# A first attention of 2048 small per-token attentions, rewritten from elementwise products into matmuls over groups of eight tokens

## The chip, the cores and the metric

The kernel runs on one core of one Trainium2 chip. The core has TensorE (PE, with its weight loads listed as PEld), VectorE (DVE), ScalarE (ACT), GpSimd (POOL) and SyncE (SP, which issues the transfers). The metric is the device time of one execution in microseconds (us), the median of the runs; lower is better.

## The reference, cut to what matters

Two layers follow each other, each an attention and a feed-forward block with a residual and a layer norm. Only the first attention is changed. For it `x` and `ctx_1024` have the shape (8, 256, 256), and every one of the 2048 tokens is an attention of its own: its 256 numbers are 16 heads of 16, and the heads of the token attend to each other under a causal mask.

```python
qh = q.reshape(B, S, 16, 16); kh = k.reshape(B, S, 16, 16); vh = v.reshape(B, S, 16, 16)
scores = jnp.einsum('bsqd,bskd->bsqk', qh, kh) / math.sqrt(16)
scores = jnp.where(jnp.tril(jnp.ones((16, 16), dtype=bool)), scores, -1e18)
attn = jax.nn.softmax(scores, axis=-1)
out = jnp.einsum('bsqk,bskd->bsqd', attn, vh)
...
x = x + _L0_xattn_ref(_layernorm(x, axis=-1), ctx_1024, ctx_1024)
x = x + _L0_ffn_ref(_layernorm(x, axis=-1), L0_ffn_w_gate, L0_ffn_w_up, L0_ffn_w_down)
```

The feed-forward block quantizes with one scale over all tokens, so it starts only when every token's first attention is done. The second attention is an ordinary one over 256 tokens and 16 heads.

## The kernel before

Tokens lie on the 128 partitions, so there are T = 16 tiles of 128 tokens with 256 numbers each (`X`). The first attention goes tile by tile through all five engines. For a tile ScalarE normalises the queries (`z_tile`, L714). VectorE multiplies every query head with every key head that the mask lets through, 160 pairs of 16 numbers per token, in four instructions (`products`, L1038). TensorE sums the 16 products of a pair: sixteen f32 matmuls with the identity as weights add up 160 columns (`sum_products`, L1578). ScalarE unpacks the sums (L725), VectorE takes the row maximum and subtracts it (L1064, L1072), ScalarE exponentiates (L733), VectorE sums and inverts (L1087, L1099), and GpSimd scales the weights (L500). GpSimd and VectorE multiply the weights with the values (`weighted`, L212) and add pairs of them (`add_pairs`, L223), TensorE sums again with the identity (L1594), and ScalarE writes the tile back (`keep`, L738). In between VectorE rounds the feed-forward weights to 4 bits (L1057 to L1093), in one of 16 chunks per step. TensorE turns all weights at the end (`turn_weights`, L1564), and ScalarE copies them out of PSUM (L762).

Around this work: the constants (identity, mask) are built on GpSimd at the start (L459 to L486), TensorE waits for them (`const_ready`). SP issues all loads from one queue. When the last tile is written, VectorE takes the statistics of the next layer norm (`norm_stats(3)`, first instruction L981) and normalises (L1005), and the feed-forward block begins.

The second attention stands in this kernel already in the form that the change gives to the first. Queries and keys are split into three bf16 parts (high, rest and mid, low), laid six deep beside each other and turned by TensorE with a bf16 identity (`parts`, L1708), and copied from PSUM by ScalarE and VectorE (`turned_copy`, L453). One bf16 matmul over 96 rows then gives nearly f32 scores (L1749). VectorE takes the negated row maxima (L1346), TensorE turns them (L1783), and the scores are made again, transposed (L1761), with the maximum added by a second matmul with selector rows (L1763). ScalarE exponentiates (L892), and f32 matmuls with 32 weight columns weigh the values, four of them beside each other in the array (L1775). Every engine's instructions stand in an order written by hand.

Of the kernel before, what the change touches and what calls it, by code (L numbers as in the profile page):

```python
# [8 lines left out]
BF16 = mybir.dt.bfloat16  # L9
# [7 lines left out]
P = 128  # L17
EPS = 1e-5
MASKED = -1e18

# [54 lines left out]
def build(nc, A, out):  # L75
# [16 lines left out]
    with es:  # L92
# [15 lines left out]
        causal = small[:, 0:H * H]  # L108
# [6 lines left out]
        z = [sb(f"z{i}", [P, D]) for i in range(2)]  # L115
# [15 lines left out]
        const_ready = sem("const_ready")  # L131
# [18 lines left out]
        QR = 4  # L150
        NB = H // QR
        PAIRS = [QR * QR * b * (b + 1) // 2 for b in range(NB + 1)]
        C = arena[:, 0:T * D].rearrange("p (t d) -> p t d", t=T)
        a0 = T * D
        prod, prod2 = [], []
        for k in range(2):
            n = HD * PAIRS[NB]
            prod.append(arena[:, a0:a0 + n].rearrange("p (j d) -> p j d", d=HD))
            a0 += n
        for k in range(2):  # L160
            prod2.append(arena[:, a0:a0 + H * D].rearrange("p (k j) -> p k j", k=H))
            a0 += H * D
# [12 lines left out]
        sraw, sm = [[small[:, H * H * (1 + 2 * a + k):H * H * (2 + 2 * a + k)].rearrange("p (q k) -> p q k", q=H)  # L175
                     for k in range(2)] for a in range(2)]
        rmax = sb("rmax", [P, H])
        rsum = sb("rsum", [P, H])
        rinv = sb("rinv", [P, 2, H])
        shift = sb("shift", [P, T])  # L180
        shift_ready = sem("shift_ready")
        z0_done = sem("z0_done")
        prod_done = sem("prod_done")
        sum_done = sem("sum_done")
        raw_done = sem("raw_done")
        less_max_ready = sem("less_max_ready")
        exp_ready = sem("exp_ready")
        rinv_done = sem("rinv_done")
        p_ready = sem("p_ready")
        pool_product = sem("pool_product")  # L190
        pv_pool = sem("pv_pool")
        pv_dve = sem("pv_dve")
        total_done = sem("total_done")
        x1_done = sem("x1_done")
        bn_ready = sem("bn_ready")

        def valid(t):

            return not isinstance(t, int) or 0 <= t < T

        def pairs(par, b):

            return prod[par][:, PAIRS[b]:PAIRS[b + 1], :].rearrange("p (q k) d -> p q k d", q=QR)

        def ctx_tile(t, nk):
            return C[:, ds(t, 1), 0:HD * nk].rearrange("p a (k d) -> p (a k) d", d=HD)

# [1718 lines left out]
```

## Time and profile before

| what | us |
|---|---|
| median of 3 runs (901.17 to 907.95) | 901.35 |
| the profiled execution's own time | 907.02 |
| span of the profiled execution, first to last instruction | 905.2 |
| TensorE busy in the span | 710.5 (78%) |
| VectorE busy | 596.8 (66%) |
| ScalarE busy | 322.1 (36%) |
| GpSimd busy | 296.5 (33%) |

The profile is of one execution. Its mean granted TensorE clock was 0.892 of full speed. The trace is read by stages, since each stage has another limit: the first attention comes first, then the feed-forward block, the second attention, and the experts. Matmuls are pipelined, so the time of one matmul in a row is longer than its distance from the next; the distances of starts in a timeline give the pace.

### The profile page before, as it was taken

To read this page: it belongs to the slowest core of one execution; us is meant where nothing else is said; L and a number is where in the kernel's file an instruction comes from. 1 tells how busy PE (TensorE), PEld (TensorE's weight loads), DVE (VectorE), ACT (ScalarE), POOL (GpSimd) and SP (SyncE) were. 2 spreads that over 40 slices of the span, in tenths; PEclk is the share of its full clock that TensorE was granted. 3 is DMA by queue.
4 is the path that set the end of the run, shared out by engine and by line. 5 is a ranking of instruction groups with operands and counts; after the bars stand their busy time and mean duration, and the time that the engine had idled before them with its cause. 6 is when DMAs were issued, how large, how long until landed. Compare 5 with 4: busy or idle time off the path is not lost.

```text
span 905.2 us, 13370 instructions
## 1 busy us (share of the span) xinstructions
PE 710.5 (78%) x4102; PEld 517.2 (57%) x4103; DVE 596.8 (66%) x1145; ACT 322.1 (36%) x556; POOL 296.5 (33%) x269
## 2 busy tenths in 40 slices
PE   3999999997799830009967989988998796379996
PEld 3788887876344310008755767766676473247674
DVE  7799999989533993784535776686677642523332
ACT  1211111114545884213333654655654532012221
POOL 3576667763001993950001001001001000034442
PEclk9999999998899975558977999999999975579998
DMA  9200000000000000000092000000000024022320
GB/s 309 63 1 0 0 0 0 0 0 1 0 0 0 0 1 0 0 0 0 1 351 67 13 2 13 12 0 12 0 0 23 16 102 163 23 74 87 98 85 18
DMA packets 24255, 34.76 MB, mean 38 GB/s; under 512 B 2014, under 2 KB 19680, under 8 KB 23968
## 3 DMA queue, kind: packets, MB, share of 16 engines
q1 hardware_dynamic: 21280, 26.23, 8.6%
q0 software_dynamic: 2944, 8.13, 3.0%
q8 instruction: 17, 0.28, 0.1%
q14 instruction: 14, 0.11, 0.0%
HBM read 27.80 MB, written 7.47 MB: 39 GB/s over the span
## 4 chain that ended last, share of the span: by engine, by line
PE 47%; DVE 30%; issue 11%; POOL 5%; ACT 4%; DMA 2%; DVEq 1%; SPq 0%; POOLq 0%; ACTq 0%
DVE arena L1038 7%; PE PS L1633 7%; PE PS L1654 5%; PE PS L1859 5%; PE PS L1874 4%; PE PS L1775 4%; PE PS L1693 3%; DVE negm L1346 3%; PE PS L1578 3%; PE PS L1761 2%; PE PS L1749 2%; PE PS L1763 2%; DVE arena L212 2%; PE PS L1723 2%; POOL sig L534 1%
## 5 line engine op out<-in xcount | busy, mean ns | idle before, releaser
L1578 PE MATMUL PS<-arena,ident 128*128 128x160 f32 x512 | 141.5, 447 | 0.0
L1578 PEld LDWEIGHTS PS<-arena,ident 128*128 128x128 f32 x512 | 106.2, 211 | 29.4
L1654 PE MATMUL PS<-wspace,work 128*128 128x256 f32 x192 | 44.3, 396 | 80.4 <-DVE work L1247 80.4
L1346 DVE TENSOR_REDUCE negm<-PS 128x2 f32<-128x512 f32 x128 | 86.6, 685 | 14.9 <-PE PS L1749 14.4
L1633 PE MATMUL PS<-zT,wspace 128*128 (+1 forms) x192 | 87.5, 608 | 8.2 <-ACT arena L789 4.2
L1038 DVE TENSOR_TENSOR arena<-z,arena 128x256 f32<-128x256 f32 (+1 forms) x64 | 90.6, 1475 | 0.7 <-ACT z L714 0.7
L1654 PEld LDWEIGHTS PS<-wspace,work 128*128 128x128 f32 x192 | 38.3, 200 | 86.9 <-DVE work L1247 81.2
L212 POOL TENSOR_TENSOR arena<-small,arena 128x768 f32<-128x768 f32 (+1 forms) x32 | 72.5, 2286 | 3.5 <-POOL small L500 3.4
L576 POOL CAST zT<-wspace 128x1536 bf16<-128x1536 f32 x7 | 10.3, 1467 | 188.5 <-DVE wspace L1293 188.5
L1633 PEld LDWEIGHTS PS<-zT,wspace 128*128 128x128 f32 x192 | 36.0, 193 | 59.1 <-issue 41.8
L1761 PE MATMUL PS<-arena 96*128 96x256 bf16 x256 | 66.6, 285 | 2.3 <-ACT sig L892 1.8
L1763 PE MATMUL PS<-sig,select_row 96*128 96x256 bf16 x256 | 66.3, 284 | 0.0
L892 ACT ACTIVATE pt_more<-PS 128x512 f32<-128x512 f32 x64 | 38.2, 597 | 61.1 <-PE PS L1763 60.2
L609 POOL DMA_INDIRECT arena<-rows_zx,row_src x23 | 22.6, 984 | 111.2 <-DVE row_src L1511 104.5
L1749 PE MATMUL PS<-arena 96*128 96x256 bf16 x256 | 50.5, 281 | 10.7 <-DVE negm L1346 8.5
L1154 DVE TENSOR_REDUCE amax<-arena (+1 forms) x48 | 32.7, 680 | 33.8 <-ACT arena L789 33.8
L223 POOL TENSOR_TENSOR arena<-arena 128x384 f32<-128x384 f32 (+1 forms) x32 | 47.8, 1513 | 1.3
L1859 PE MATMUL PS<-arena,work 128*128 x92 | 45.2, 615 | 0.6 <-ACT work L953 0.6
L725 ACT ACTIVATE small<-PS 128x16 f32<-128x16 f32 (+1 forms) x64 | 7.9, 209 | 105.8 <-PE PS L1578 105.8
L1874 PE MATMUL PS<-arena,wspace 128*128 x184 | 43.6, 380 | 0.8 <-ACT wspace L958 0.8
L1594 PEld LDWEIGHTS PS<-arena,ident 128*128 128x128 f32 x256 | 41.7, 201 | 3.1
L1708 PE MATMUL PS<-identb,zT 128*96 128x128 bf16 x512 | 39.0, 224 | 5.5 <-DVE zT L1341 3.8
(238 smaller groups left out, 1455.0 us busy)
## 6 DMA issues: line engine op xcount, KB each, us to landing
arena<-in_L_ffn_W_dram SPq DMA_DIRECT2D x2, 4096.0 KB, 21.2
X<-in_x_dram SPq DMA_DIRECT2D x4, 512.0 KB, 8.5
arena<-in_ctx_dram SPq DMA_DIRECT2D x4, 512.0 KB, 9.4
rows_zx<-X SPq DMA_DIRECT2D x4, 512.0 KB, 3.7
rows_zx<-zT SPq DMA_DIRECT2D x4, 512.0 KB, 3.0
arena<-in_L_ffn_b_dram SPq DMA_DIRECT2D x1, 2048.0 KB, 6.9
sig<-in_ctx_dram SPq DMA_DIRECT2D x4, 256.0 KB, 2.8
work<-in_ctx_dram SPq DMA_DIRECT2D x4, 256.0 KB, 2.8
```

The costliest lines, as they stand in the source:

```text
L212: ins = eng.tensor_tensor(prod2[par][:, 0:nk, QR * HD * b:QR * HD * (b + 1)].rearrange("p k (q d) -> p k q d", q=QR), sm[par][:, QR * b:QR ...
L223: ins = eng.tensor_tensor(v[:, :, 0, :], v[:, :, 0, :], v[:, :, 1, :], ALU.add)
L1038: ins = dve.tensor_tensor(pairs(par, b), zt[:, QR * b:QR * b + QR, :].unsqueeze(2).broadcast_to((P, QR, nk, HD)), ctx_tile(t, nk).unsqueez ...
L1346: dve.tensor_reduce(negm[:, :, h], s_bank[h % 2], AX.X, ALU.max, negate=True).then_inc(max_done, 1)
L1578: ins = pe.matmul(PS[:, par, 0:PAIRS[NB]], ident[:], prod[par][:, :, d], start=False, stop=(d == HD - 1))
L1633: ins = pe.matmul(PS[:, f, :], wT[:, k, P * f:P * f + P], zT[:, k, ds(cc * CH, CH)], start=(k == 0), stop=(k == KD - 1))
L1654: ins = pe.matmul(PS[:, 6 + par, 0:D], ok[par][:, f, :], downT[:, f, :], start=(f == 0), stop=(f == KF - 1))
L1749: ins = pe.matmul(s_bank[h % 2][:, q, :], stackT[par][0][:, h, P * q:P * q + P], stackT[par][1][:, h, :], start=True, stop=True)
L1761: pe.matmul(st_bank[h % 2][:, k, :], stackT[par][1][:, h, P * k:P * k + P], stackT[par][0][:, h, :], start=True, stop=False)
L1763: ins = pe.matmul(st_bank[h % 2][:, k, :], select_row[:, h, :], negT[h // LAG % 2], start=False, stop=True)
L1859: ins = pe.matmul(PS[:, 2 + par, :], ezT[par][:, k, :], W1[:, ds(e * KD + k, 1), :].rearrange("p a f -> p (a f)"), start=(k == 0), stop=(k ...
L1874: ins = pe.matmul(PS[:, 6 + par, 0:D], hT[par][:, f, :], W2[:, ds(e * K1 + f, 1), :].rearrange("p a d -> p (a d)"), start=(f == 0), stop=( ...
```

## The change

It rewrites the first attention and moves the weight work.

The 2048 tokens are taken as NS = 4 stacks of 4 tiles. For each tile the queries (o = 1) and the keys (o = 0) make a unit, 32 units in all: the tile is split into bf16 parts (`high`, `rest`, `mid`, `low`), TensorE turns it in 16 transposes (`prepare`), and ScalarE and VectorE copy one half each (96 rows of 1024, `take_half0`, `take_half1`) into stacks in which eight tokens times 16 heads are 128 columns. Below the 96 rows lie 25 rows of mask, loaded once by four transfers (`mask_in`), so that every contraction is over 121 rows (`ROWS`). A group of eight tokens is then one 128x128 score matmul, of which the 16x16 blocks on the diagonal count. A block is four groups (one of each tile of the stack), and 64 blocks (`NBLK`) follow each other. For block i the loops of the engines run, each in its own order:

- TensorE: `scores(i)`, 4 bf16 matmuls; `scores_less_max(i-5)`, 8; every fourth block `turn_max` (one transpose) and `values0` (16 matmuls with 32 columns); at the blocks in `UNIT_AT` (8 of 16 in blocks 0 to 47) `prepare` for the next stack; at `WEIGHTS_AT` (blocks 48 to 64) `turn_weights`; at `BACK_AT` `turn_back` (4 f32 transposes); `weigh0(i-7)`, 4 f32 matmuls with 32 weight columns, one in each quarter of the array.
- VectorE: `row_max0(i)`; `take_half1`; every fourth block `max_parts0` and `take_turned`; `rest_of` and, for queries, `low`; statistics of x in blocks 0 to 8; the scales of the weights in blocks 9 to 13; `take_back` (reciprocal, product, sum into `X`) and `bn`.
- ScalarE: `exp(i-5)`, every fourth block `take_values` and `take_out`; `take_half0`; `z_of` and `high0` for queries; `copy_weights`.
- GpSimd: `key_parts0` (two copies, two subtractions), `query_mid`, and from stack 2 on one of 8 chunks of the rounding of the weights (`weight_chunk`, four instructions).

The eight units of the first stack are made ahead of the loop, each with buffers of its own (`FIRST_UNITS`, `START`). The identity is built by VectorE from a ramp instead of by GpSimd; GpSimd builds the mask patterns, VectorE spreads them (`mask_src`, `select_row`). The loads are put in another order: ctx ahead of x, the feed-forward weights between the second and third quarter.

```diff
-            pe.wait_ge(const_ready, 1)
...
+            def scores(b):
+                sn, par, j = where(b)
+                if j == 0:
+                    pe.wait_ge(half0_ready, 8 * (sn + 1))
+                    pe.wait_ge(half1_ready, 8 * (sn + 1))
+                if b == 0:
+                    pe.wait_ge(mask_in, 16 * 4)
+                wait(pe, a_max, b - 1)
...
+                for c in range(NC):
+                    ins = pe.matmul(PS[:, b % 2, P * c:P * c + P], group(qst[par], c, j), group(kst[par], c, j),
+                                    start=True, stop=True)
...
+            def weigh0(b):
...
+                for c in range(NC):
+                    ins = pe.matmul(PS[QB * c:QB * c + QB, 4 + m % 2, P * (b % 4):P * (b % 4) + P],
+                                    val[m % 2][:, 4 * (b % 4) + c, :], prob[b % 4][:, P * c:P * c + P],
+                                    start=True, stop=True)
...
+            for i in range(NBLK + PV_LAG):
+                if i < NBLK:
+                    scores(i)
+                if 0 <= i - S2_LAG < NBLK:
+                    scores_less_max(i - S2_LAG)
+                if i % 4 == 0 and 4 <= i <= NBLK:
+                    turn_max(i // 4 - 1)
+                if i % 4 == 3 and i < NBLK:
+                    values0(i // 4)
+                if i in UNIT_AT:
+                    prepare(UNIT_AT[i])
+                if i in WEIGHTS_AT:
+                    turn_weights(WEIGHTS_AT[i])
+                if i in BACK_AT:
+                    turn_back(*BACK_AT[i])
+                if i >= PV_LAG:
+                    weigh0(i - PV_LAG)
+            for qq in range(4):
+                turn_back(NS - 1, qq)
...
+            def take_half1(u):
...
+                dve.tensor_copy(half_stack(u, 1), half_psum(u, 1)).then_inc(half1_ready, 1)
+            def row_max0(b):
...
+                dve.tensor_reduce(neg0[:, m % 2, 4 * k:4 * k + 4], PS[:, b % 2, :].rearrange("p (c k) -> p c k", c=NC),
+                                  AX.X, ALU.max, negate=True).then_inc(a_max, 1)
...
+            low(3)
+            dve.wait_ge(pat_ready, 2)
+            for o in range(2):
+                dve.tensor_copy(mask_src[o]...).then_inc(mask_ready, 1)
+            dve.tensor_copy(select_row[:], ...).then_inc(select_ready, 1)
...
+            first_norm(2, 4, 8)
+            for u in (3, 5, 7):
+                take_half1(u)
```

## Rows read from the trace of the kernel before

**Rows 1.** Busy time by stretch: PE, PEld, DVE, ACT, POOL, granted clock, DMA share
```profile
100.00:150.00 50.00, 49.98 (x218) 40.17 (x217) 49.99 (x77) 6.65 (x28) 35.59 (x22) 1.00 0.00 0
```
**Rows 2.** Timeline, start and length, at the end of the first attention
```profile
218.56 0.19 DVE L981 TENSOR_TENSOR mean<-stats 128x16 f32<-128x16 f32 x1
```
**Rows 3.** Instruction groups of the first 232 us: busy us, mean ns
```profile
L1578 PE MATMUL PS<-arena,ident 128*128 128x160 f32 x512 | 141.5, 447 | 0.0
L1038 DVE TENSOR_TENSOR arena<-z,arena 128x256 f32<-128x256 f32 (+1 forms) x64 | 90.6, 1475 | 0.7 <-ACT z L714 0.7
```
**Rows 4.** Timeline of the start
```profile
4.49 1.41 DVE L1020 BATCH_NORM_STATS2 stats<-X 128x6 f32<-128x256 f32 x4 [3.00 <-DMA X<-in_x_dram]
8.07 0.16 DVE L1022 SCALAR_TENSOR_TENSOR shift<-mean,rstd 128x4 f32<-128x4 f32 x1
13.14 0.28 POOL L462 TENSOR_SCALAR_AFFINE_SELECT ident<-ident 128x128 f32<-128x128 f32 x1 [11.88 <-issue]
14.45 0.90 PE L1576 MATMUL PS<-small,ident 128*128 128x160 f32 x2 [14.45 <-POOL magic L469]
```
**Rows 5.** Instruction groups of one round of the second attention, shapes apart
```profile
L1346 DVE TENSOR_REDUCE negm<-PS 128x2 f32<-128x512 f32 x16 | 10.8, 686 | 1.1 <-PE PS L1749 1.0
L892 ACT ACTIVATE pt_more<-PS 128x512 f32<-128x512 f32 x8 | 4.8, 597 | 7.4 <-PE PS L1763 7.3
L453 ACT COPY arena<-PS 96x1024 bf16<-96x1024 bf16 x4 | 4.0, 1003 | 1.8 <-PE PS L1708 1.8
L453 DVE COPY arena<-PS 96x1024 bf16<-96x1024 bf16 x4 | 2.7, 682 | 1.2 <-PE PS L1708 1.2
L875 ACT CAST zT<-wspace 128x768 bf16<-128x768 f32 x2 | 1.7, 831 | 3.7 <-DVE wspace L1293 3.7
L580 POOL CAST zT<-wspace 128x1024 bf16<-128x1024 f32 x2 | 2.1, 1040 | 8.5 <-DVE wspace L1335 8.5
L1308 DVE TENSOR_TENSOR work<-PS,den 128x256 f32<-128x256 f32 x2 | 0.8, 424 | 0.1
```
**Rows 6.** Instruction groups of the first 232 us, other small operations
```profile
L500 POOL TENSOR_TENSOR small<-small,rinv 128x256 f32<-128x256 f32 x16 | 10.2, 640 | 46.7 <-DVE rinv L1099 46.7
L1046 DVE BATCH_NORM_STATS2 stats<-X (+1 forms) x16 | 6.0, 374 | 0.0
L1125 DVE TENSOR_REDUCE amax<-arena 128x1 f32<-128x1024 f32 x4 | 4.9, 1220 | 0.1
```
**Rows 7.** Timeline of TensorE in the second attention: distances of starts give the pace
```profile
564.54 0.61 PE L1708 MATMUL PS<-identb,zT 128*96 128x128 bf16 x8
564.99 0.38 PE L1749 MATMUL PS<-arena 96*128 96x256 bf16 x2
...
569.44 1.07 PE L1775 MATMUL PS<-pt_more,wspace 128*32 128x256 f32 x16
570.44 0.28 PE L1761 MATMUL PS<-arena 96*128 96x256 bf16 x1
...
577.92 0.47 PEld L1672 LDWEIGHTS PS<-ident,sig 128*128 128x128 f32 x4
```
**Rows 8.** Busy time by stretch and granted clock in the second attention
```profile
470.00:473.30 3.30, 2.82 (x25) 2.47 (x25) 1.96 (x3) 1.01 (x1) 0.00 (x0) 0.50 1.10 348
473.40:476.80 3.40, 2.30 (x36) 2.00 (x36) 1.37 (x2) 1.93 (x3) 0.00 (x0) 1.00 1.10 348
558.00:591.00 33.00, 29.43 (x286) 22.78 (x285) 23.76 (x50) 17.82 (x28) 2.49 (x3) 1.00 0.03 9
736.30:739.60 3.30, 3.19 (x30) 2.88 (x29) 1.19 (x3) 2.17 (x4) 0.00 (x0) 1.00 0.00 0
740.00:748.00 8.00, 7.53 (x38) 6.52 (x37) 2.59 (x8) 2.37 (x4) 0.00 (x0) 0.50 0.19 66
```
**Rows 9.** Timeline: the same VectorE instruction with GpSimd busy and with GpSimd idle
```profile
205.77 1.70 DVE L1076 TENSOR_TENSOR arena<-arena 128x288 f32<-128x288 f32 x1
...
214.41 0.46 DVE L1076 TENSOR_TENSOR arena<-arena 128x288 f32<-128x288 f32 x1
```

More of the change, by code:

```diff
@@ L19 @@
 MASKED = -1e18
+BIG = 1e18
 class Count:
@@ L188, in build @@
[L188 to L206, printed above, removed]
@@ L515, in all_max @@
+            for u in range(FIRST_UNITS, 8 * NS):
+                if u % 2 == 0:
+                    key_parts0(u)
+                else:
+                    query_mid(u)
+                    if u // 2 >= 8:
+                        weight_chunk(u // 2 - 8)
             def all_max(k, slot):
@@ new lines, in _ @@
+            for u in (0, 2, 4, 6):
+                high0(u)
+            first_deviation(1, 0, 4)
+            mid0(0)
+            mid0(2)
+            z_of(1)
+            high0(1)
+            mid0(4)
+            mid0(6)
+            z_of(3)
+            high0(3)
+            take_half0(0)
+            z_of(5)
+            high0(5)
+            take_half0(2)
+            z_of(7)
+            high0(7)
+            for u in (4, 6, 1):
+                take_half0(u)
+            first_deviation(2, 4, 8)
@@ new lines, in turn_max, with values0 @@
+            def turn_max(m):
+                pe.wait_ge(a_neg, m + 1)
+                pe.transpose(NEGB0, nst0[:, m % 2, :], identb[:]).then_inc(a_turned, 1)
+            def values0(m):
+                bank_free(BANK6, "values", m)
+                for k in range(4):
+                    sn, par, j = where(4 * m + k)
+                    for c in range(NC):
+                        ins = pe.matmul(PS[:, 6, QB * (4 * k + c):QB * (4 * k + c) + QB], group(kst[par], c, j),
+                                        comb[0:ROWS, :], start=True, stop=True)
+                ins.then_inc(v_done, 1)
@@ new lines, in scores_less_max @@
+            def scores_less_max(b):
+                sn, par, j = where(b)
+                m = b // 4
+                wait(pe, a_exp, b - 1)
+                if b % 4 == 0:
+                    pe.wait_ge(a_negt, m + 1)
+                for c in range(NC):
+                    dst = PS[:, 2 + b % 2, P * c:P * c + P]
+                    pe.matmul(dst, group(kst[par], c, j), group(qst[par], c, j), start=True, stop=False)
+                    ins = pe.matmul(dst, select_row[:, 4 * (b % 4) + c, :], negt0[:, m % 2, :], start=False, stop=True)
+                ins.then_inc(a_second, 1)
@@ L1617, in _ @@
+            for qq in range(4):
+                turn_back(NS - 1, qq)
             for t in range(T):
```

709 lines of the change are left out of this document (439 added, 270 removed).

## The prediction, as it was made before the changed kernel ran

> **What bounds the kernel now.** I read the busy time by stretch first, to find the limit of the stage that is changed. From 40 to 200 us VectorE and TensorE have no idle time: between 100 and 150 us VectorE is busy 49.99 of 50.00 us and TensorE 49.98 [rows 1]. The groups of instructions say with what: 64 products of 1475 ns are 90.6 us of VectorE, and 512 identity matmuls are 141.5 us of TensorE [rows 3]. The timeline gives the end: the statistics of the next layer norm start at 218.56 us [rows 2], and as the quantized block needs all tokens, nothing later can start earlier. So the question is when that instruction runs in the changed kernel. What follows it is the same code; its own path is VectorE's statistics and normalising, and I take it as moved and unchanged. The weight turning that overlaps it today moves ahead of it, which shortens nothing that VectorE sets.
>
> The second attention is a worked example of the new form, so its round of 33 us is the next view: TensorE is busy 29.43 of it and VectorE 23.76, at the full clock [rows 8]. The groups of this round and the starts in TensorE's timeline give the prices [rows 5, 7].
>
> **Prices.** TensorE: eight bf16 transposes start 0.45 us ahead of what follows, 56 ns for a weight load and 128 columns [rows 7]. I take that for the new pairs of 128 columns too. Sixteen tiled f32 instructions of 256 columns take 1.00 us until the next matmul starts [rows 7]; the new `weigh0` has eight of 128 columns, a quarter of the streaming, but the whole change-over, and I take 0.45 us (bounds 0.25, in proportion, and 0.50, half). A block is then 12 pairs, 0.67 us, a `weigh0`, 0.45, and a quarter of `values0`, 16 pairs by four, 0.22: 1.34 us. A unit adds 16 pairs, 0.90 us; a `turn_back` or a weight group four f32 transposes, 0.47 us by their weight loads [rows 7].
>
> VectorE: `row_max0` is 0.686 us [rows 5]. `take_half1` has no row: 1024 bf16 values out of PSUM took 0.682 us where the source was contiguous [rows 5], the new source steps by 128 values, and 1024 f32 values took 1.22 us [rows 6]; those are the bounds, and I take 1.2, because the fast row is the only one under 1.2 for 1024 values and the new source lacks what sets it apart. `rest_of` and `low` are 0.42 us each and a `take_back` 1.2 us in three instructions (by 0.424 for 256 values, with gaps) [rows 5]; statistics of a tile 0.37 us [rows 6]; the small operations behind four tiles of statistics 2.3 us (4.49 + 1.41 = 5.90 to 8.07 + 0.16) [rows 4].
>
> ScalarE: 0.60 us for an exponential, a take of values or outputs, or a weight group; 1.0 for `take_half0`; 0.83 for `high0` [rows 5]. GpSimd: two-source operations 0.64 us for 256 values [rows 6], one-source 1.04 us for 1024 [rows 5]. `key_parts0` is 0.78 + 0.64 + 0.52 + 0.64 and gaps, 2.8 us; `query_mid` 0.52; a weight chunk of 576 values 2 x 1.44 + 2 x 0.6 = 4.1 us.
>
> **Start.** Today GpSimd's first select runs at 13.14 us after 11.88 us in which it waits for nothing shown, and TensorE waits for it until 14.45 [rows 4]. The identity on VectorE takes this off the path for the keys: its some 16 tiny instructions end by about 4 us, while the first quarter lands. The mask pattern still comes from GpSimd: five selects and the comb put `pat_ready` at some 16 us and `query_mid` of the first query at 17, and VectorE's `low(1)` waits for it. Walking VectorE's list: two `rest_of` and the first norm end at 10.4 us; `low`, `rest_of` and one `take_half1` at 15.6; the wait to 17; one `take_half1`, `rest_of`, `low` to 19.5; three spreading copies (2048 values; 1.1 to 2.4 us each by 1.22 for 1024) to 24; four halves and the rest to 29; the second `first_norm` to 32.6; three halves to 36. ScalarE waits for the same norm and ends at 34.5. The mask's four transfers, 1.6 MB, can start once their source is spread, at 22 us, and have 14 us, which I take to be enough. So `scores(0)` runs at about 36 us (33 with fast copies, 39 with slow ones).
>
> **The loop, by engine and stack.** Blocks 0 to 15, VectorE: 16 x 0.686 = 11.0, 8 halves 9.6, max parts and turned maxima 2.2, rest and low 3.4, statistics 2.9, a norm with its trip to ScalarE 4.4, weight scales 4 x 1.37 and 0.6, 6.1: 39.6, with gaps 42 us. TensorE needs 16 x 1.34 + 8 x 0.90 = 28.6, so VectorE sets 42.
>
> Blocks 16 to 31: VectorE 26.2 and gaps, TensorE 28.6, ScalarE 9.6 + 4.8 + 8.0 + 5.8 = 28.2, GpSimd 4 x (2.8 + 0.52 + 4.1) = 29.7. Four engines nearly level, each in a fixed order: 35 us. The GpSimd column counts, because VectorE's two-source instructions stop while GpSimd's run: L1076 took 1.70 us with it busy and 0.46 without [rows 9]. That adds about 0.35 us to each of 12 instructions.
>
> Blocks 32 to 47: VectorE adds four `take_back` and four statistics, 6.3, to 26.2, with gaps 2.5 and that stop 4: 39 us. Blocks 48 to 63, no units: TensorE 16 x 1.34 + 4 x 0.47 + 12 x 0.47 = 29, with waits 32 us. Tail: seven blocks of lag 8.3, the last take 1.3, four turned quarters at 1.35 and four statistics 1.6: 16.6 us.
>
> The sum is 36 + 42 + 35 + 39 + 32 + 16.6 = 200.6 us against 218.56 [rows 2], 18 us less. The profiled execution took 907.02 us, so 889; the median of the runs shown lies 5.67 lower, at 901.35, so I forecast 883.
>
> **Rivals.**
>
> A. The clock. The new block has 0.67 us of full 128-column work in some 2.3 us; the rest of TensorE's time is transposes, 32-column work and waits. In the last round of the second attention the clock was 2.4 GHz from 736.3 to 739.6, with eight-column matmuls and transposes for more than half of its busy 3.19 us, and fell to 1.2 GHz for 740 to 748 though TensorE was busy 7.53 of 8.00 us [rows 8]. Against it: in the steady rounds with about as many transposes it stayed full for 33 us, and it rose at 473.4 after a stretch, 470.0 to 473.3, that held bf16 transposes alone [rows 8]. The Trainium skill (TensorE: Matmul & The Clock Gate, Part 4: PE-mode transpose) says that transposes do not count as TensorE being busy; the rise at 473.4 goes against that here, and if the page held, this rival would be the likeliest. At 1.2 GHz every price doubles: 2.5 us a block and 1.7 us a unit, 3.4 us a block over all. A slow block costs 1.1 us; the gain is gone after 17 of 64 and the kernel is over 1% slower after 25; all 64 give 883 + 69 = 952. This is the side on which I am wrong if the sign is wrong. Chance 0.20.
>
> B. Dearer pairs, or waits between the engines. If a weight load is not hidden under 128 columns, a pair costs up to the 0.12 us that one of four f32 weight loads of 128 columns takes [rows 7]; TensorE then needs 53 us in each of the first three stacks and 46 in the last, 57 more than above: 940. A quarter of that, or a tenth more waits in every stack, is 895 to 900, no change. The Trainium skill (TensorE: Matmul & The Clock Gate, Back-to-back issue gap) gives about 81 ns for a sustained pair at 128 columns; as an estimate from that page the sum would be 897. For this rival speaks that the row of 56 ns has weights of 96 columns, the new pairs of 128; against it, that the row hides those whole [rows 7]. Chance 0.19.
>
> C. Faster copies. If `take_half1` runs at 0.68 us, 32 of them save 16 us, of which the start and the VectorE-bound stacks keep 12: 871. Chance 0.08.
>
> **How the numbers follow.** The forecast itself has 0.53, with its own range from 866 (halves and waits at their lower bounds) to 892. Forecast and C make faster by over 1%, 0.61; B is within 1%, 0.19; A is slower, 0.20. One per cent, 9 us, is about what a measurement of this kernel can tell from no change. The range that leaves out 2 in 10 goes from 864, below C's middle, to 920, which takes in B and the mildest part of A.
>
> **What would show it.** In the changed profile: `scores` first at 33 to 39 us; VectorE's statistics L981's successor at about 200 us; stacks of 42, 35, 39 and 32 us by the first `row_max0` of each; `take_half1` at 1.2 us; 56 ns between score matmuls; a granted clock of 1.00 in most stretches between 45 and 185 us. I am wrong if the clock is 0.50 in whole stacks, if TensorE has no idle time in blocks 0 to 15, or if GpSimd's `key_parts0` are what TensorE waits for.

## The result, and the profile after

The changed kernel takes 893.95 us (median of 20 runs, 888.35 to 903.18) against 902.29 us for the kernel before on the same chip (20 runs, 899.86 to 907.95). The ratio is 0.990, with a 95% interval from 0.988 to 0.993: 8.3 us or 1% faster, where 883 us, 2%, was forecast. The profiled execution took 891.42 us.

The timeline of the changed kernel (start, length, engine, line, what, and in brackets the idle time before it with its releaser) shows the end of the attention, the start, and one wait that the prediction does not have:

```profile
21.76 5.06 SPq L749 DMA_DIRECT2D arena<-work  x4
40.92 1.01 PE L1824 MATMUL PS<-arena 121*128 121x128 bf16 x8 [12.63 <-DMA arena<-work]
45.69 0.24 POOL L579 IOTA zero<- 128x128 f32 x1 [19.04 <-DMA rows_zx<-zero]
46.07 0.82 POOL L611 CAST wspace<-zT 128x768 bf16<-128x768 f32 x1
209.95 0.18 DVE L1135 TENSOR_TENSOR mean<-stats 128x16 f32<-128x16 f32 x1
```

The last row answers to [rows 2]: the next norm's statistics start at 209.95 us instead of 218.56, 8.6 us earlier. That is the gain of the medians, 8.3 us, within what a trace can tell; 18 us were forecast, to 200.6. (The two profiled executions differ by 15.6 us; where the other 7 us come from is shown at the first run below.) The second row is `scores(0)`: TensorE has been idle for 12.63 us, waiting for the mask's four transfers (L749), which were issued at 21.76. The third is GpSimd, idle for 19.04 us, waiting for the transfer of the zero rows before it may split the first key unit of the second stack (L611).

The busy time by stack (PE, PEld, DVE, ACT, POOL, granted clock, DMA share, GB/s), each from the first `row_max0` of one stack to that of the next, and the last to the statistics, has to be held against 42, 35, 39 and 32 + 16.6 = 48.6 us:

```profile
41.55:87.51 45.96, 30.24 (x423) 24.82 (x422) 36.57 (x70) 25.30 (x36) 16.58 (x27) 0.78 0.04 13
87.51:125.12 37.61, 30.29 (x520) 24.46 (x518) 26.47 (x45) 25.70 (x41) 28.38 (x36) 0.95 0.01 2
125.12:167.20 42.08, 32.26 (x536) 26.38 (x534) 33.20 (x62) 25.63 (x41) 26.15 (x33) 0.96 0.01 2
167.20:209.95 42.75, 37.68 (x581) 29.74 (x578) 29.89 (x79) 25.33 (x46) 0.00 (x0) 0.99 0.01 2
```

So 9.35 us are missing: +5.55 in the start (41.55 against 36, of which 0.6 is the step from `scores(0)` to the first `row_max0`), +3.96, +2.61 and +3.08 in three stacks, -5.85 in the last. [rows 1] had two engines without idle time; here no engine is full in the first three stacks. In the first, VectorE is idle for 9.4 of 46 us, TensorE for 15.7.

The groups of instructions from 30 to 210 us give the prices and the waits ahead of them:

```profile
L1222 DVE TENSOR_REDUCE neg<-PS 128x4 f32<-128x512 f32 x64 | 43.7, 683 | 18.1 <-PE PS L1824 18.0
L1217 DVE COPY arena<-PS 96x1024 bf16<-96x1024 bf16 x27 | 32.8, 1219 | 19.6 <-PE PS L1804 19.6
L863 ACT COPY arena<-PS 96x1024 bf16<-96x1024 bf16 x27 | 27.0, 1006 | 13.8 <-PE PS L1804 13.7
L1804 PE MATMUL PS<-identb,wspace 128*96 128x128 bf16 x384 | 29.7, 238 | 15.5 <-DVE wspace L1208 10.3 <-ACT work L875 4.7 <-POOL wspace L617 0.4
```

The prices hold: `row_max0` 683 ns (forecast 686), `take_half1` 1219 (1.2 us), `take_half0` 1006 (1.0). What was not priced stands behind the second bar: `prepare` (L1804) waits 10.3 us for VectorE's `low` (L1208), and both halves' copies wait for `prepare`.

### The profile page after: what moved, and what is told of

Same layout as the page of the kernel before. It is cut to its first block, busy times and chain, and to the rows that moved or that the text cites. A ratio compares the mean times of both kernels' runs of the same rounds, so it can differ in the third digit from the quotient of the medians.

```text
span 889.7 us, 15873 instructions
## 1 busy us (share of the span) xinstructions
PE 646.6 (73%) x5398; PEld 467.9 (53%) x5399; DVE 547.1 (61%) x1126; ACT 408.0 (46%) x616; POOL 235.6 (26%) x289
## 4 chain that ended last, share of the span: by engine, by line
PE 51%; DVE 21%; issue 11%; ACT 7%; POOL 6%; SPq 2%; DMA 1%; DVEq 1%; POOLq 0%; ACTq 0%
PE PS L1944 5%; PE PS L1923 5%; PE PS L2148 5%; PE PS L2163 4%; DVE negm L1552 4%; PE PS L1983 4%; PE PS L2065 3%; PE PS L1804 3%; PE PS L2051 2%; PE PS L2039 2%; PE PS L2013 2%; PE PS L2053 2%; PE PS L1862 2%; PE PS L1824 2%; POOL sig L647 2%
## 5 line engine op out<-in xcount | busy, mean ns | idle before, releaser
L2051 PE MATMUL PS<-arena 96*128 96x256 bf16 x256 | 64.8, 279 | 2.6 <-ACT sig L1046 1.8
L2053 PE MATMUL PS<-sig,select_row 96*128 96x256 bf16 x256 | 64.5, 278 | 0.0
L689 POOL CAST zT<-wspace 128x1536 bf16<-128x1536 f32 x7 | 10.3, 1468 | 188.9 <-DVE wspace L1499 188.9
L869 ACT ACTIVATE sig<-PS 128x512 f32<-128x512 f32 x64 | 38.3, 598 | 42.5 <-PE PS L1851 42.2
L2039 PE MATMUL PS<-arena 96*128 96x256 bf16 x256 | 49.8, 278 | 10.7 <-DVE negm L1552 8.5
L1804 PE MATMUL PS<-identb,wspace 128*96 128x128 bf16 x448 | 35.5, 242 | 29.1 <-DVE wspace L1208 24.0
L1222 DVE TENSOR_REDUCE neg<-PS 128x4 f32<-128x512 f32 x64 | 43.7, 683 | 18.1 <-PE PS L1824 18.0
L1217 DVE COPY arena<-PS 96x1024 bf16<-96x1024 bf16 x32 | 38.8, 1218 | 19.6 <-PE PS L1804 19.6
L1804 PEld LDWEIGHTS PS<-identb,wspace 128*96 128x96 bf16 x448 | 31.8, 141 | 31.3 <-DVE wspace L1208 16.9
L1824 PE MATMUL PS<-arena 121*128 121x128 bf16 x256 | 27.4, 236 | 25.4 <-DMA arena<-work 12.6
L943 ACT ACTIVATE arena<-PS,qs 128x512 f32 (+1 forms) x48 | 32.6, 679 | 27.0 <-PE PS L1923 25.0
L989 ACT ACTIVATE work<-arena,magic,qs 128x768 f32 (+1 forms) x16 | 16.1, 1025 | 60.0 <-DVE qs L1350 37.4
```

The costliest lines, as they stand in the source:

```text
L1217: dve.tensor_copy(half_stack(u, 1), half_psum(u, 1)).then_inc(half1_ready, 1)
L1222: dve.tensor_reduce(neg0[:, m % 2, 4 * k:4 * k + 4], PS[:, b % 2, :].rearrange("p (c k) -> p c k", c=NC), AX.X, ALU.max, negate=True).then ...
L1804: ins = pe.transpose(bank[:, P * h:P * h + P], part_buf[slot(u)][:, 8 * half + h].rearrange("p a d -> p (a d)"), identb[:])
L1824: ins = pe.matmul(PS[:, b % 2, P * c:P * c + P], group(qst[par], c, j), group(kst[par], c, j), start=True, stop=True)
L2039: ins = pe.matmul(s_bank[h % 2][:, q, :], stackT[par][0][:, h, P * q:P * q + P], stackT[par][1][:, h, :], start=True, stop=True)
L2051: pe.matmul(st_bank[h % 2][:, k, :], stackT[par][1][:, h, P * k:P * k + P], stackT[par][0][:, h, :], start=True, stop=False)
```

## The experiments

How far a single trace repeats bears on all that follows, so it comes first.

**The changed kernel once more.**

> The changed kernel once more, for how far one execution's trace repeats. If the stacks' times are the kernel's: scores(0) within 0.5 us of 40.92, norm_stats(4) within 1 us of 209.95, and what lies behind it within 2 us of 679.8. If single executions scatter by several us, differences of 1 to 2 us between the traces of other runs say nothing.

893.45 us (12 runs). Its timeline:

```profile
41.52 1.01 PE L1824 MATMUL PS<-arena 121*128 121x128 bf16 x8 [13.22 <-DMA arena<-work]
212.31 0.19 DVE L1135 TENSOR_TENSOR mean<-stats 128x16 f32<-128x16 f32 x1
```

It scatters more than expected: 0.6 us at `scores(0)`, 2.4 us at the statistics. Differences of up to 2.4 us between two traces therefore decide nothing below. Behind the statistics the profiled executions of all changed versions take between 676.3 and 686.4 us for the same code; the medians carry that scatter too. Most of it arises in one place, the last round of the second attention. These rows are the 50 us that begin 500 us behind the statistics, in the kernel before and in the first trace of the changed one:

```profile
718.56:768.56 50.00, 41.19 (x264) 29.23 (x262) 20.52 (x60) 16.43 (x28) 0.00 (x0) 0.67 0.33 123
709.95:759.95 50.00, 37.23 (x280) 27.24 (x278) 22.54 (x68) 17.49 (x30) 0.00 (x0) 0.81 0.38 138
```

Up to there VectorE's norm statistics and reciprocals come at the same distance from the statistics in both traces, within 0.3 us. In these 50 us the kernel before, at a granted clock of 0.67 instead of 0.81, falls 7 us behind. The two traces of changed versions that take over 686 us have 0.67 there, too.

**The masks' wait split in two.** The first stacks' wait covers two transfers, the other two are waited for at block 16.

```diff
-                    pe.wait_ge(mask_in, 16 * 4)
+                    pe.wait_ge(mask_in[0], 16 * 2)
+                if b == NJ:
+                    pe.wait_ge(mask_in[1], 16 * 2)
```

> Edit: TensorE's first scores wait only for the two mask transfers of the first pair of stacks; the other two are waited for at block 16. Theory M (the four transfers of 400 KB run one after another, so the first two land near 31 us): scores(0) starts when the last half is copied, 34.5 us instead of 40.92. What is then late is GpSimd, which still waits until 45.6 us for the zero rows, so that prepare(8) stays at 49 us: of the 6.4 us only 2 to 4 are left at block 16, median 890 to 892 against 894 for the changed kernel. Rival S (the four share the queues and land together): scores(0) stays at 40.9 us and the time at 894. Rival P (the zero rows' wait is hidden by the blocks): all 6.4 us are left, 887.5.

895.43 us. The timeline:

```profile
36.14 1.01 PE L1826 MATMUL PS<-arena 121*128 121x128 bf16 x8 [6.19 <-DVE arena L1217]
47.19 0.24 POOL L579 IOTA zero<- 128x128 f32 x1 [19.09 <-DMA rows_zx<-zero]
50.62 1.62 PE L1804 MATMUL PS<-identb,wspace 128*96 128x128 bf16 x13 [6.71 <-POOL wspace L617]
213.07 0.18 DVE L1135 TENSOR_TENSOR mean<-stats 128x16 f32<-128x16 f32 x1
```

Theory M holds for the start: `scores(0)` runs at 36.14 us and now waits for VectorE's last half, as forecast. Nothing is left of it at the end, less than M expected: GpSimd still waits for the zero rows, `prepare` (the third row) waits 6.71 us for the key parts behind them, and from 45 to 50 us VectorE, ScalarE and TensorE do nothing at all. The first stack takes 54.0 us instead of 46.0.

**GpSimd's wait moved.** The wait for the zero rows and the three iotas behind it go behind GpSimd's loop over the units.

```diff
-            pool.wait_ge(zero_out, 16)
-            pool.iota(iota_r, ...)
...
                         weight_chunk(u // 2 - 8)
+            pool.wait_ge(zero_out, 16)
+            pool.iota(iota_r, ...)
```

> Edit: GpSimd's wait for the zero rows and the three iotas behind it are moved behind its loop of key parts and weight chunks. Theory Z (the wait holds up the second stack): key_parts0(8) runs at 27 to 30 us instead of 46.1, prepare(8) in its place of block 5 at about 46.5 us instead of 49.1, scores(16) 2 to 3 us earlier than 86, median 891 to 892. Rival V (VectorE and the rounds of blocks set the pace): prepare(8) earlier, but scores(16) moves by under 1 us, median 893 to 894.

894.29 us, statistics at 208.40 us, 1.6 us earlier than in the first trace of the changed kernel and 3.9 than in the second. The median shows no gain, and the first `row_max0` of block 16 moves by 0.6 us against the first trace: rival V. `scores(0)`, at 41.18 us, still waits for the masks, and the key parts that are now early (27 us) have nothing to hurry.

**Both.**

> Both edits, that of the masks and that of GpSimd's wait. Theory M with Z: scores(0) at 34.5 us, scores(16) near 78 us, norm_stats(4) near 201.5 us instead of 209.95, median 885 to 886, which is what the prediction had less its undersized stacks. Rival S: as the wait alone, 891 to 894. Rival G (given back: the second and third stacks are held by the inputs of their units or by a slower clock): norm_stats(4) gains under 5 us, 889 to 890.

886.21 us, ratio to the kernel before 0.981 (0.976 to 0.987). `scores(0)` at 35.41 us, statistics at 203.75, 6.2 us earlier than in the first trace of the changed kernel and 8.6 than in the second. Each edit alone gives nothing in the median, both together 7 to 8 us: the two waits end within 5 us of each other and cover each other. That is theory M with Z, 2 us short of its 201.5. The stacks are 45.25, 37.55 and 42.18 us, as they were; the gain is the start's.

**The identity back on GpSimd.** One part of the change undone.

```diff
+            g.mark(pool.memset(ident[:], 0.0))
+            g.wait()
+            g.mark(pool.affine_select(out=ident[:], in_=ident[:], ...))
+            g.wait()
+            pool.tensor_copy(identb[:], ident[:]).then_inc(ident_ready, 1)
```

> One part undone: GpSimd builds the identity again, ahead of its patterns (VectorE's ramp stays and feeds nothing). prepare(0) then waits for it until about 14.3 us instead of 10.71, and the patterns come 1.1 us later. Theory M (the masks set scores(0)): scores(0) moves by those 1 to 1.5 us alone, to 42 us, median 895. Rival H (the halves' chain sets it): by 3.5 us or more, to 44.5 us, 897.5 or above.

893.8 us. `prepare(0)` starts at 13.22 us instead of 10.71, `scores(0)` at 41.92. Theory M: building the identity on VectorE brings at most 1 us at `scores(0)` and nothing in the median of this kernel, because the masks come last.

**Low ahead of the copy.** On the version with both edits, one line of VectorE's loop moves up.

```diff
                     row_max0(i)
+                if i in L_AT:
+                    low(L_AT[i])
                 if i in UNIT_AT:
                     take_half1(UNIT_AT[i])
```

> On the version with both edits. Edit: in VectorE's list a query unit's last subtraction (low) stands before the copy of the unit ahead (take_half1) instead of behind it, so that it no longer waits for that unit's transposes. Theory L (waits between engines fill the three stacks: from 36 to 120 us TensorE's transposes wait 18.5 us for low): stacks 0 to 2 shorten by 2 to 4 us each, norm_stats(4) at 194 to 199, median 874 to 879. Rival V (VectorE's own list, its order aside, sets the stacks): within 1.5 us of 203.75. Rival Q (GpSimd's copy, which low needs, is not there yet, and VectorE now waits for that ahead of the copy): 204 to 208.

879.37 us, ratio 0.976 (0.971 to 0.981). The longest waits between 36 and 119 us, without the edit (us in total, times, longest):

```profile
DVE arena L1218 <- PE PS L1805: 13.2, 15, 1.9
PEld PS L1805 <- DVE wspace L1209: 10.3, 8, 3.8
ACT arena L864 <- PE PS L1805: 9.2, 11, 1.6
PE PS L1805 <- DVE wspace L1209: 8.2, 6, 3.7
```

and with it, up to 114 us:

```profile
DVE arena L1218 <- PE PS L1805: 7.9, 11, 1.2
PEld PS L1805 <- issue: 6.5, 5, 2.4
ACT arena L864 <- PE PS L1805: 4.6, 8, 0.8
```

The waits of TensorE for `low` (L1209) are gone; what stands in their place (the row with "issue") comes to 6.5 us. They were some 10 us: the rows of matmuls (8.2) and of their weight loads (10.3) are the same stalls seen twice, so the 18.5 us of the expectation count most of them double. The copies behind them wait 5.3 us less on VectorE and 4.6 on ScalarE. Its stacks, in the same columns as above:

```profile
36.01:77.48 41.47, 29.64 (x427) 24.88 (x425) 36.46 (x70) 25.44 (x36) 13.45 (x20) 0.81 0.13 38
77.48:114.25 36.77, 29.84 (x517) 24.55 (x516) 27.28 (x46) 25.11 (x40) 27.45 (x35) 0.95 0.01 2
114.25:154.12 39.87, 31.74 (x532) 26.25 (x530) 32.70 (x61) 25.18 (x41) 26.74 (x37) 0.96 0.01 2
154.12:196.87 42.75, 37.68 (x581) 29.74 (x578) 29.89 (x79) 25.33 (x46) 0.00 (x0) 0.98 0.01 2
```

VectorE's busy time in the first stack is the same (36.46 against 36.57 us), and the stack is 3.8 us shorter than with both edits alone. It was the order, not the sum.

> The version with both edits and the earlier low once more, against the changed kernel on the same chip: norm_stats(4) at 196 to 198 if it repeats, median 12 to 14 us below that of the changed kernel (13.1 by the traces) if nothing behind the attention gives it back.

883.32 us (6 runs), 10.1 below the changed kernel on the same chip; statistics at 198.72 us, stacks of 42.34, 36.74 and 40.66 us. The gain repeats, somewhat smaller.

**The same line alone, on the changed kernel.**

> On the changed kernel itself: the earlier low alone, masks and GpSimd's wait as they are. Theory L (the waits for low are lost time wherever the stacks start): stacks 0 to 2 together 5 to 7 us shorter than 46.0, 37.6 and 42.1, norm_stats(4) at 203 to 205 instead of 209.95, median 887 to 889. Rival X (the late key parts of unit 8 hide it in stack 0): 2 to 3.5 us, from stacks 1 and 2 alone, 206.5 to 208.

888.54 us, statistics at 203.29 us, 6.7 to 9 us earlier, stacks of 42.7, 36.8 and 39.8 us. Theory L: the order costs this wherever the stacks start, and it adds up with the two waits.

**VectorE's load moved.** The weight scales go from the first stack to the second, and GpSimd's chunks, which need them, to later units.

```diff
-        NORM_AT, SCALE_AT = 8, 13
+        NORM_AT, SCALE_AT = 8, 24
...
-                    if u // 2 >= 8:
-                        weight_chunk(u // 2 - 8)
+                    if u // 2 >= 10:
+                        weight_chunk(u // 2 - 10)
+            weight_chunk(6)
+            weight_chunk(7)
```

> On the version with both edits. Edit: VectorE's scale reductions of the feed-forward weights (four of 1.26 us and 1.2 us behind them) go from blocks 9 to 13 to blocks 20 to 24, GpSimd's chunks accordingly to later units (the last two behind its loop). Theory V (VectorE's list sets stack 0, and stack 1 has room): scores(16) 5 to 6 us earlier, stack 1 longer by at most 2, norm_stats(4) at 199 to 201. Rival B (it is not one engine's sum but the chain of waits that is full in both stacks): the gain of stack 0 comes back as the same loss of stack 1, norm_stats(4) at 203 to 204.5.

891.66 us, statistics at 207.50 us. The first stack is 41.18 us instead of 45.25, the second 44.53 instead of 37.55: 6.2 us of VectorE's work gain 4.1 in one place and cost 7.0 in the other, though VectorE was busy for only 26.2 of the 37.55 us there. This is rival B, and beyond it. GpSimd's part of the edit isn't the cause, since its first chunk waits only 0.64 us for the scales; but the granted clock of the second stack is 0.85 here, 0.95 without the edit, and how much of the 7.0 us is the clock's isn't shown.

```profile
101.00 1.21 POOL L589 TENSOR_TENSOR arena<-arena 128x576 f32<-128x576 f32 x1 [0.64 <-DVE arena L1313]
77.53:122.06 44.53, 34.49 (x520) 27.92 (x518) 31.17 (x52) 25.93 (x41) 20.94 (x28) 0.85 0.01 2
```

**The clock.** Matmuls that nothing reads keep TensorE from idling. A first version, on the one with both edits, had 64 of them ahead of `scores(0)` and 12 ahead of each query unit:

```diff
+            def keep_busy(bank, n):
+                for _ in range(n):
+                    pe.matmul(PS[:, bank, 0:P], identb[:], identb[:], start=True, stop=True)
             def prepare(u):
+                if u >= FIRST_UNITS and u % 2:
+                    bank_free(BANK7, "half1", u)
+                    keep_busy(7, 12)
```

> On the version with both edits. Edit: matmuls that nothing reads are put in front of scores(0) (64 of 128x128) and of each query unit's wait (12 each), so that TensorE is seldom idle. Theory C (the granted clock of 0.50 to 0.83 in stack 0 is what the stack lost): the clock is 0.95 or more from 36 to 81 us, scores(16) at 76 to 78 us instead of 80.5, norm_stats(4) at 198 to 200. Rival W (the waits for other engines set the pace, whatever the clock): the clock is higher, but scores(16) moves by under 1.5 us, or is later by the extra matmuls' own time.

887.9 us; the clock was still 0.50 from 36 to 45 us, so this tested little. The second, on the version with the earlier `low`, has more of them:

```diff
+                if 1 <= i < NJ * 3 and i % 4 != 3:
+                    ...
+                    keep_busy(5 if m < 1 else 4 + (m - 1) % 2, 12 if i < 5 else 8)
```

> On the version with both edits and the earlier low (stack 0 there 36.0 to 77.5 us at a granted clock of 0.50 to 0.99, norm_stats(4) at 196.87). Edit: matmuls that nothing reads, as in the run with 76 of them, and besides 12 before each of the first scores and 8 before three of four later ones up to block 47, in PSUM banks that are free then. Theory C (TensorE's low clock is what is left of stack 0's shortfall): the clock at 0.95 or more from 36 to 75 us, stack 0 in 38 to 39 us instead of 41.5, norm_stats(4) at 191 to 194. Rival W (the other engines set the pace): clock as high, stack 0 at 41 us or more, norm_stats(4) at 196 or later. If the clock stays low although TensorE has work, neither is tested.

888.62 us. Its stacks:

```profile
35.99:77.40 41.41, 32.49 (x579) 28.35 (x577) 36.47 (x70) 25.55 (x36) 13.57 (x20) 1.00 0.15 39
77.40:118.18 40.78, 36.20 (x664) 31.16 (x662) 26.51 (x45) 25.91 (x40) 28.16 (x36) 1.00 0.01 2
```

The clock is full through the first stack, and the stack takes what it took at 0.81: 41.41 against 41.47 us. In the second, where it had been 0.95 anyway, the extra matmuls cost 4 us, and in the third, at 0.96 as before, 4.3. So rival W for any clock that is bought with such matmuls. What a full clock would give for nothing stays open: their own cost in the first stack may hide up to a few us.

**The start's order.** VectorE computes the second set of norms (4.0 us) between the copies of the last halves, and has 3.2 us of idle time at 14.5. On the version with both edits the norms go there:

```diff
             rest_of(3)
+            first_norm(2, 4, 8)
             low(1)
...
             take_half1(1)
-            first_norm(2, 4, 8)
```

> On the version with both edits (its row maxima: block 0 at 36.0 us, 16 at 81.3, 32 at 118.8, 48 at 161.0; norm_stats(4) at 203.75). Edit: the second set of token norms (4.0 us of VectorE at 27.6 to 31.7, between the copies of the last halves) goes to VectorE's idle 3.2 us at 14.5 to 17.75, its square root on ScalarE to where it fits. Theory H (with the masks split, the last halves set scores(0)): last half at 31.5, scores(0) at 32 us, everything 3.4 us earlier, norm_stats(4) near 200.4. Rival M (the first two mask transfers, whose landing no run has shown yet, are next in line): scores(0) at 33 to 35 us, a gain of 0 to 2.4 us.

887.93 us. `scores(0)` at 33.79 us, and the timeline names the next in line, rival M: [4.21 <-DMA arena<-work]. The first two mask transfers had been issued at 22.95, so these two take 10.8 us. The statistics come at 206.32, at the edge of the scatter and not earlier: the first stack takes 47.75 us instead of 45.25. The same on the version with the earlier `low`, with the masks' copies moved up too:

> On the version with both edits and the earlier low (scores(0) at 35.39, norm_stats(4) at 196.87). Edit: the second set of norms moves to VectorE's idle time at 14.5 us, as in the run that moved it alone (there last half 31.97, first mask transfers landed 33.8, scores(0) 33.79), and the mask's two copies go ahead of low(1), so that the transfers are issued near 21 us. Theory H (start and stacks add up): scores(0) near 32 us, norm_stats(4) at 193 to 194, median 875 to 876. Rival K (as in that run, what the start gains is given back in stack 0, where TensorE then runs more at the lower clock): norm_stats(4) at 196 to 199, median 879 or more.

```diff
+            dve.wait_ge(pat_ready, 2)
+            for o in range(2):
+                dve.tensor_copy(mask_src[o]...).then_inc(mask_ready, 1)
             low(1)
```

881.13 us, `scores(0)` at 32.40, statistics at 196.04 us: of 3 us at the start 0.8 is seen at the end, within the scatter. That is rival K's outcome; that the lower clock takes the rest isn't shown.

**Inputs a block earlier.**

```diff
-        Z_AT = {i - 4: u for i, u in UNIT_AT.items() if u % 2}
-        H_AT = {i - 3: u for i, u in UNIT_AT.items() if u % 2}
+        Z_AT = {i - 5: u for i, u in UNIT_AT.items() if u % 2}
+        H_AT = {i - 4: u for i, u in UNIT_AT.items() if u % 2}
```

> On the version with both edits and the earlier low. Edit: ScalarE's normalisation of a query unit and its first copy (z_of, high0), and VectorE's first subtraction behind it, one block earlier. Theory E (the unit's inputs are still late: VectorE waits 2.4 us for high0 from 36 to 115 us, with up to 1.7 us at once, and all behind it with it): norm_stats(4) 1.5 to 3 us earlier than 196.87. Rival N (these waits are off the path, or come back at the next): within 1 us.

882.07 us, statistics at 198.45 us, between the two traces without the edit (196.87 and 198.72), so no gain is seen. Against the first of them one stack gains 1.2 us and the next two lose 1.1 and 2.1. Rival N.

**All edits, as a candidate.**

> All edits of the two runs above it together, as a candidate for the fastest version. If start and early inputs both pay: scores(0) near 32 us, norm_stats(4) at 190.5 to 192.5, median 872 to 874. If only the start pays: 193 to 194 and 875 to 876. If neither: 196 to 198 and 879.

877.35 us, statistics at 194.97 us, between the cases of the forecast; stacks of 40.2, 36.8 and 42.5 us. `scores(0)`, at 32.06 us, waits for the mask transfers again.

> The version with all edits once more: norm_stats(4) at 194 to 196, 1 to 3 us below the version without the edits of the start if these are worth what the first trace showed; the same within 1 us if not.

878.19 us (6 runs), ratio to the kernel before 0.972 (0.969 to 0.975), statistics at 194.99 us. It is the fastest version run here, 15 us below the changed kernel on the same chip, and 5.1 us below the version without the edits of the start and the early inputs (883.32), more than the 1 to 3 expected. As neither stood out alone, which of them brings it isn't shown.

**Why the masks are slow.** The transfers carry 32 rows instead of 25, that is more bytes.

```diff
-                    sp.dma_start((qst, kst)[o][par][6 * HD:ROWS],
-                                 mask_src[o][0:ROWS - 6 * HD].unsqueeze(1).broadcast_to((ROWS - 6 * HD, NC, H * P)))\
+                    sp.dma_start((qst, kst)[o][par][6 * HD:P],
+                                 mask_src[o].unsqueeze(1).broadcast_to((QB, NC, H * P)))\
```

> On the changed kernel itself. Edit: the four mask transfers carry 32 rows instead of the 25 that are used (the seven more lie below the 121 rows that any matmul reads), 28% more bytes; nothing else. Theory K (a transfer of 25 rows keeps only a few of the 16 DMA engines busy: from 22 to 27 us, with nothing but these transfers under way, the DMA share is 0.24 at 75 GB/s, against 1.05 at 345 GB/s while the loads run): with 32 rows all of them work, the four land by 30 us, and scores(0) runs when the last half is copied, at 34.5 to 36 us instead of 40.9 to 41.5. The end gains little by it alone, as GpSimd's wait for the zero rows stands: norm_stats(4) at 206 to 212, median 889 to 894. Rival B (bytes out of and into a few rows set it): 28% more takes 24 us, scores(0) at 45 to 46 us, median 897 or more. The Trainium skill (DMA: Bandwidth & Descriptors, Why a DMA increments its semaphore by 16 and not by 1) has a rule for theory K: the number of engines is the largest up to 16 that divides the transfer's outermost dimension, 5 of 25 and 16 of 32.

The DMA share (second number from the right) and GB/s, in the changed kernel with 25 rows:

```profile
14.00:21.00 7.00, 4.09 (x67) 3.79 (x65) 4.21 (x7) 6.94 (x10) 3.89 (x13) 1.00 1.05 345
22.00:27.00 5.00, 2.15 (x20) 2.16 (x21) 5.00 (x7) 0.00 (x0) 2.06 (x7) 0.75 0.24 75
23.30:26.80 3.50, 1.96 (x19) 1.96 (x20) 3.50 (x6) 0.00 (x0) 2.06 (x7) 0.68 0.32 99
```

and with 32:

```profile
22.00:27.00 5.00, 2.17 (x23) 2.15 (x24) 5.00 (x7) 0.00 (x0) 2.06 (x7) 0.82 0.79 153
23.90:27.90 4.00, 3.07 (x31) 3.05 (x32) 4.00 (x8) 0.00 (x0) 2.06 (x7) 0.66 0.97 182
27.00:31.00 4.00, 1.24 (x12) 1.02 (x10) 3.45 (x19) 1.39 (x3) 0.00 (x0) 0.80 0.98 182
```

From 22 to 27 us the share is 0.24 with 25 rows and 0.79 with 32. These 5 us begin with about 1 us in which few bytes move (share 0.04 from 21.8 to 23.2 us in the changed kernel), while the last load before lands (at 22.8 and 23.8 us). From then on to the next transfers, at 26.9 and 28.0, nothing else is under way, and the shares are 0.32 and 0.97. `scores(0)` starts at 35.50 instead of 40.92, though 28% more bytes are moved. Rival B falls. Theory K holds for the cause and was off in the size: the transfers land at 35.5, not at 30 us, and `scores(0)` still waits for them, because even at a share near 1 they move 182 GB/s where the loads had 345. Why they do isn't shown. The Trainium skill (DMA: Bandwidth & Descriptors, Why a DMA increments its semaphore by 16 and not by 1) has the rule: a transfer gets as many engines as the largest number up to 16 that divides the outermost dimension on both of its sides, which is 5 for 25 rows and 16 for 32. The trace agrees: 5 of 16 is 0.31, beside the measured 0.32, and 16 of 16 is 1, beside 0.97. The median, 892.99 us, is that of the changed kernel, and the statistics come at 210.58: as with the split wait, GpSimd's wait for the zero rows (until 43.3 us) takes the gain.

The same in the version with all edits:

> The version with all edits, with mask transfers of 32 rows. There scores(0), at 32.1 us, had waited for the first two transfers. Theory K: it now waits for the last half, 31 to 32 us; norm_stats(4) at 194 to 195, median 877 to 878.5, the same as without. Rival B: scores(0) at 35 us, median 880 or more.

879.23 us, statistics at 197.88 us. Both forecasts missed: `scores(0)` comes at 32.61 us, as without, but it still waits for the transfers, and the statistics are 2.9 us later than without.

```profile
32.61 0.67 PE L1827 MATMUL PS<-arena 121*128 121x128 bf16 x6 [3.14 <-DMA arena<-work]
```

Here the transfers are issued at 20.17 us, while the last quarter of x still loads; that load lands 13.0 us after its issue instead of 9.9, so both share the engines. More rows bring nothing in this version, and whether they cost the 2.9 us, which is only a little over the scatter, isn't shown.

## Why the prediction was wrong in size, and where it was right

- **The start, 36 us: the step that failed first is "have 14 us, which I take to be enough".** The four transfers took 19 us (21.76 to 40.9), at a DMA share of 0.32 until the next loads begin. It was a duration taken without any row. The walk through VectorE's list beside it was right: with the masks' wait split, `scores(0)` ran at 36.14, 35.41 and 35.39 us, each time released by the last half. Its price: 4.9 us at `scores(0)`.
- **A wait that was not in the sum at all: GpSimd's for the zero rows**, in front of its first key parts. The prediction followed GpSimd's list to the first `query_mid` and took it up again at block 16; the wait lies between. Alone it costs nothing that the median shows; it is what takes back the gain once the masks are early. Both together are worth 6 to 9 us at the statistics and 7 to 8 in the median.
- **Blocks 0 to 47: the terms "39.6, with gaps 42", 35 and 39 were too small by 4.0, 2.6 and 3.1 us.** The sums of VectorE's busy time were high in the first stack (36.6 for 39.6 us) and low by under 1 us in the next two (26.5 for 26.2, 33.2 for 32.5); what failed is the allowance for gaps. `low` of a unit stood behind the copy of the unit ahead, which waits for that unit's transposes, while the next transposes wait for `low`. With `low` first, the stacks came to 41.5, 36.8 and 39.9 us, and 42.3, 36.7 and 40.7 in the repeat, which is within 2 us of the forecast. This is rival B's second half, "a tenth more waits in every stack", for three of the four stacks, and its 895 to 900 us are nearest to what came. That the number fits so well is partly luck, as it has neither the late start nor the short last stack in it.
- **"VectorE sets 42" was wrong as a mechanism.** VectorE idled for 9.4 us in that stack. Taking 6.2 us from it moved the loss to the next stack. The stop of VectorE beside GpSimd, taken as some 4 us a stack behind that, came to less: `low` took 0.63 us and `rest_of` 0.52 in the second stack, 0.75 and 0.62 in the third, instead of 0.42, which is 1.2 and 2.1 us for the eight of them.
- **The last stack and the tail, 48.6 us, were too large by 5.85.** `weigh0` takes 0.36 us instead of 0.45, sixteen `values0` 0.48 instead of 0.9 (both by the distance of starts), and the 3 us of waits are not there: with no units to make, TensorE is busy for 24.70 of the first 24.80 us, at full clock. It is the only stack in which an engine sets the pace by itself. This error hid almost 40% of the others, which make 15.2 us: without it the forecast would have been further off.

```profile
180.73 0.56 PE L1837 MATMUL PS<-comb,arena 121*128 121x32 bf16 x16
181.21 0.42 PE L1862 MATMUL PS<-sig,work 128*32 128x128 f32 x8
181.57 0.40 PE L1824 MATMUL PS<-arena 121*128 121x128 bf16 x4
167.20:192.00 24.80, 24.70 (x401) 19.99 (x399) 16.93 (x42) 16.98 (x32) 0.00 (x0) 1.00 0.01 3
```

- **The pair's 56 ns was right.** The timeline of the changed kernel at full clock has a matmul every 58 ns:

```profile
180.26 0.22 PE L1850 MATMUL PS<-arena 121*128 121x128 bf16 x1
180.32 0.22 PE L1851 MATMUL PS<-negt,select_row 96*128 96x128 bf16 x1
180.38 0.22 PE L1850 MATMUL PS<-arena 121*128 121x128 bf16 x1
```

  The 81 ns of the Trainium skill (TensorE: Matmul & The Clock Gate, Back-to-back issue gap) for a sustained pair of 128 columns don't show here.
- **Rival A, the clock,** did not come: 0.78, 0.95, 0.96 and 0.99 in the four stacks. The first stack begins at 0.50 until 51 us, behind the 12.63 us in which TensorE waited for the masks, and has 0.61 from 61 to 66 us, where TensorE works for 1.33 of 5 us.

```profile
41.55:51.00 9.45, 6.17 (x63) 4.95 (x62) 6.31 (x15) 3.95 (x5) 5.00 (x10) 0.50 0.18 58
61.00:66.00 5.00, 1.33 (x18) 1.16 (x16) 4.32 (x15) 2.53 (x4) 3.42 (x5) 0.61 0.00 0
```

  The second and third stack hold 128 transposes of units each and run at 0.95 and 0.96. That does not fit what the Trainium skill (TensorE: Matmul & The Clock Gate, Part 4: PE-mode transpose) says, that transposes do not count as TensorE being busy in the way that matmuls do, as far as the matmuls in between let it be seen. The rival's price had a slip: twice 1.34 and 0.90 are 2.7 and 1.8 us, not 2.5 and 1.7.
- **Rival C** fell: 1219 ns, as taken.
- **"Moved and unchanged"** for the rest was right. Behind the statistics it takes 686.6 us before (905.2 less 218.56), and 679.8 and 679.7 in the two traces after, but the 7 us arise 500 us behind the statistics, at the granted clock of 0.67 instead of 0.81. The quantized block's first matmul comes 15.9 us behind the statistics before and after, so the weight turning that moved ahead shortened nothing, as forecast.

## What to carry to other kernels

A transfer whose time is taken "to be enough" is a term of the sum like any other, and its price lies in its shape, not in its bytes alone: look for the measured row of a transfer with as few partitions, or give it a bound. In a pipeline where each engine follows a list of its own, busy times give only the floor; the gaps come from single lines that wait for another engine's latest work while something urgent stands behind them, so walk each engine's list once round the loop, the start of the slowest engine's list included, and ask of each wait what it keeps from running. And where removing a wait gains nothing, look for a second one that ends just behind it before calling the first harmless.

## What the runs showed of the hardware that was not expected

- Transfers within SBUF of 25 rows kept a third of the DMA engines busy (share 0.32 at 99 GB/s, with nothing else under way), those of 32 rows nearly all (0.97). Even then they ran at 182 GB/s, half of the loads' 345.
- With nothing but extra matmuls added, the granted clock went from 0.81 to 1.00 over a stack of 41 us, with no change of its time.
- Two executions of one program differed by up to 2.4 us at the statistics. Behind them, where all changed versions have the same instructions, the traces took 676 to 686 us, and those of 686 us had a granted clock of 0.67 instead of some 0.8 in one round of 50 us. Of the 20 runs of the changed kernel the five shortest had a mean granted clock of at least 0.874, the five longest of at most 0.867.
